# Splitting a contraction of 192 as 128 + 64 in a soft mixture of experts, and reordering the patch stage before it

## The edit

In the soft layer the contraction of 192 is split as 128 + 64 in place of 96 + 96. The 64 rows of two units that are computed alike (the two halves of the slots in phi and the logits, two experts in the first layer) are stacked on the two halves of the partitions, so that two products on 64 rows each stand next to each other in TensorE's program. The experts are written out in 16 pairs, with one piece of 128 x 2304 for both first layers and one for both second layers, four pairs deep. In the dispatch an image has three groups of slots instead of four; the third writes two half-height results, and the class rows are stored in two orders and loaded in twelve pieces. In the patch stage the sums of phi's squares stand behind the middle level instead of first, and its norms behind all gathers; the spread of the norms and the scaling of phi are moved to the start of attention, the scaling from GpSimd to VectorE. The coarse level's two gathers are stacked on partitions 0 to 47 and 64 to 111, with eight products for sixteen. The pixel level is transposed as gathered and multiplied by weights in blocks, one block for each of two images.

```diff
# patch stage
+        w0 = sb("w0", [96, 2, B * E_TOK])
...
+                phi.clear(pool)
...
-                phi.rnorms(pool)
...
+                phi.rnorms(pool)
...
+                def turn0(j):
+                    for c in range(2):
+                        mm = pe.transpose(ps[0:96, 0, c * P:(c + 1) * P],
+                                          g0[:, j, c * 8:(c + 1) * 8, :].rearrange("p g f -> p (g f)"), k.ident[:, :])
+                    mm.then_inc(tr0, 1)
+                def embed0(j):
+                    for p in range(PAIRS_):
+                        for c in range(2):
+                            mm = pe.matmul(ps[:, 2, p * P:(p + 1) * P], w0[:, c, p * P:(p + 1) * P], x0t[:, j, c, :],
+                                           start=c == 0, stop=c == 1)
+                    mm.then_inc(ym0, 1)
+                def add0(j):
+                    for p in range(PAIRS_):
+                        for q in range(2):
+                            half = slice(q * E_TOK, (q + 1) * E_TOK)
+                            mm = pe.matmul(ps[:, h_bank(j, q), p * D:(p + 1) * D], y0t[half, j, p, :], wf[half, 0, :],
+                                           start=False, stop=p == 1)
+                            if p == 1:
+                                mm.then_inc(hm, 1)
...
-                phi.column_sums(pe, 5)
                 pe.wait_ge(got2, 32)
-                for j in range(2):
-                    for b in range(B):
-                        mm = pe.transpose(ps[0:48, j, b * P:(b + 1) * P],
-                                          g2[:, j, b * 48:(b + 1) * 48], k.ident[:, :])
-                    mm.then_inc(tr2, 1)
+                for b in range(B):
+                    mm = pe.transpose(ps[0:48, 0, b * P:(b + 1) * P], g2[:, 0, b * 48:(b + 1) * 48], k.ident[:, :])
+                mm.then_inc(tr2, 1)
+                for b in range(B):
+                    mm = pe.matmul(ps[64:112, 1, b * P:(b + 1) * P], g2[:, 1, b * 48:(b + 1) * 48], k.ident[:, :],
+                                   start=True, stop=True)
+                mm.then_inc(tr2, 1)
                 pe.wait_ge(w_in, 16 * 6)
                 pe.wait_ge(xt2, 2)
-                for g in range(G_TOK):
+                for g in range(G_TOK // 2):
                     mm = pe.matmul(ps[0:E_TOK, 2, 0:64].rearrange("p (b t) -> p b t", b=B),
-                                   w2[:, g, :], x2t[:, g // 8, :, (g % 8) * 16:(g % 8 + 1) * 16],
-                                   start=g == 0, stop=g == G_TOK - 1)
+                                   w2[:, g, :], x2t[:, :, g * 16:(g + 1) * 16], start=g == 0, stop=g == G_TOK // 2 - 1)
                 mm.then_inc(ym2, 1)
...
-                pe.wait_ge(phi.ss_r, 1)
...
+                phi.column_sums(pe, 5, phi_sq)
...
-                phi.spread(pe, 0)
...
-                pe.wait_ge(by0, 1)
-                pe.wait_ge(phi.wide_r, 2)
-                turn0(0, range(PAIRS_))
-                pe.wait_ge(xt0a, 1)
-                for p in range(PAIRS_):
-                    embed0(0, p)
-                pe.wait_ge(yr0a, 1)
-                for p in range(PAIRS_):
-                    add0(0, p)
+                    for q in range(2):
+                        pe.matmul(ps[:, h_bank(j, q), 0:2 * D].rearrange("p (b d) -> p b d", b=2),
+                                  up[:, j * P:(j + 1) * P], z[:, q:q + 3:2, :], start=True, stop=False)
+                pe.wait_ge(got0a, 16 * G_TOK)
+                turn0(0)
+                pe.wait_ge(xt0, 1)
+                embed0(0)
+                pe.wait_ge(yr0, 1)
+                add0(0)
                 pe.wait_ge(k.s_attn_w, 16 * N_ATTN_W)
+                pe.wait_ge(phi.ss_r, 1)
                 shared_keys(k, pe, ksc_m, v3_m)
                 pe.wait_ge(k.s_dense, 1)
                 keep_busy(k, pe, 0, FILL_TOK)
...
-                pe.wait_ge(by0, 2)
-                pe.wait_ge(ksc_r, HC)
-                pe.wait_ge(v3_r, 1)
...
+                def level0(j):
+                    act.wait_ge(tr0, j + 1)
+                    act.activation(x0t[:, j, :, :].rearrange("p c q -> p (c q)"), ps[0:96, 0, 0:2 * P],
+                                   ACT.Copy).then_inc(xt0, 1)
+                    act.wait_ge(ym0, j + 1)
+                    act.activation(y0t[:, j, :, :].rearrange("p c q -> p (c q)"), ps[:, 2, 0:2 * P], ACT.Identity,
+                                   bias=tb[:, 0:1]).then_inc(yr0, 1)
+                phi.squares(act, phi_sq)
+                act.wait_ge(x2_zero, 1)
...
-                phi.diagonals(act)
-                phi.copy_factor(act, 0)
-                act.wait_ge(tr0, 2)
-                act.activation(x0t[:, 0, :], ps[0:48, 0, :], ACT.Copy).then_inc(xt0a, 1)
-                act.wait_ge(ym0, 2)
-                act.activation(y0t[:, 0, :], ps[0:E_TOK, 2, :], ACT.Identity, bias=tb[:, 0:1]).then_inc(yr0a, 1)
-                for p in range(PAIRS_):
-                    copy_h(0, p)
+                phi.copy_sums(act, 5)
+                level0(0)
...
# attention: GpSimd, TensorE, ScalarE, VectorE
-                scale_phi(k, pool)
...
-                norm.tensor(pe, 7, moments_known=True)
+                norm.tensor(pe, 7, moments_known=True, ahead=lambda: k.phi_norm.spread(pe, 5))
...
+                        elif c == 2:
+                            pe.wait_ge(k.s_phi_unit, 3)
...
+                k.phi_norm.diagonals(act)
...
+                k.phi_norm.scale(dve, 5)
...
# soft layer: tensors, preloads, Phi
-    k.phi = k.sb("phi", [DK, DC, ES], F32, st)
-    k.w1 = [k.sb(f"soft_w1_{r}", [DK, DC, HID], F32, st) for r in range(R)]
-    k.w2 = [k.sb(f"soft_w2_{r}", [P, HJ, D], F32, st) for r in range(R)]
+    k.phi = k.sb("phi", [P, ES + HES], F32, st)
+    k.pair_w1 = [k.sb(f"soft_pair_w1_{r}", [P, W1N], F32, st) for r in range(EARLY1)]
+    k.pair_w2 = [k.sb(f"soft_pair_w2_{r}", [P, W2N], F32, st) for r in range(EARLY2)]
...
+    for r in range(EARLY1):
+        k.preload_late += [(k.pair_w1[r][:, :], a["spair1"][r], k.s_w1[r])]
+    for r in range(EARLY2):
+        k.preload_late += [(k.pair_w2[r][:, :], a["spair2"][r], k.s_w2[r])]
...
+    def clear(self, pool):
+        pool.memset(self.halves[:, :], 0.0).then_inc(self.halves_r, 1)
+        pool.wait_ge(self.halves_r, 1)
+        for c in range(2):
+            pool.memset(self.halves[c * SB:(c + 1) * SB, c:c + 1], 1.0).then_inc(self.halves_r, 1)
+            pool.wait_ge(self.halves_r, c + 2)
...
+            pe.matmul(k.ps[:, bank, e:e + 1], sq[:, e * P:(e + 1) * P], k.ones[:, 0:1], start=e == 0, stop=False)
+        for e in range(EC // 2):
+            mm = pe.matmul(k.ps[:, bank, e:e + 5:4], sq[:, ES + e * P:ES + (e + 1) * P], self.halves[:, :],
+                           start=False, stop=e == EC // 2 - 1)
...
+    def scale(self, dve, bank):
+        k = self.k
+        dve.wait_ge(self.wide_m, 1)
+        dve.tensor_tensor(k.phi[:, 0:ES], k.phi[:, 0:ES], k.ps[:, bank:bank + 2, :].rearrange("p c n -> p (c n)"),
+                          ALU.mult).then_inc(k.s_phi_unit, 1)
         for c in range(2):
-            act.activation(self.wide[:, c * 512:(c + 1) * 512], self.k.ps[0:DK, bank + c, :],
-                           ACT.Copy).then_inc(self.wide_r, 1)
-def scale_phi(k, pool):
-    for d in range(DC):
-        pool.tensor_tensor(k.phi[:, d, :], k.phi[:, d, :], k.phi_factor[:, :], ALU.mult).then_inc(k.s_phi_unit, 1)
+            half = slice(c * SB, (c + 1) * SB)
+            dve.tensor_tensor(k.phi[half, ES:ES + HES], k.phi[half, ES:ES + HES], k.ps[half, bank + c, :],
+                              ALU.mult).then_inc(k.s_phi_unit, 1)
...
# dispatch
+                for b in range(B):
+                    sp.dma_start(dwb[:, b, :], bass.AP(tensor=cls_rows.tensor, offset=2 * ES * b,
+                                                       ap=[[0, P], [1, ES]])).then_inc(dwb_in[b], 16)
+                    for u in range(2):
+                        sp.dma_start(dwb2[u * SB:(u + 1) * SB, b, :],
+                                     bass.AP(tensor=cls_rows.tensor, offset=2 * ES * b + ES + u * HES,
+                                             ap=[[0, SB], [1, HES]])).then_inc(dwb_in[b], 16)
...
-                    for c in range(DC):
-                        at = c * P
-                        mm = pe.transpose(ps[0:DK, bank, at:at + P], k.xn[:, t, c * DK:(c + 1) * DK], k.ident[:, :])
-                    mm.then_inc(turned, 1)
+                    pe.transpose(ps[:, bank, 0:P], k.xn[:, t, 0:SA], k.ident[:, :])
+                    pe.transpose(ps[0:SB, bank, P:2 * P], k.xn[:, t, SA:D], k.ident[:, :])
+                    pe.matmul(ps[SB:P, bank, P:2 * P], k.xn[:, t, SA:D], k.ident[:, :],
+                              start=True, stop=True).then_inc(turned, 1)
...
-                        for d in range(DC):
-                            mm = pe.matmul(ps[:, 2 * (n % 2) + c, :], k.xt[:, d, t * P:(t + 1) * P],
```

(63 more changed lines are left out.)

339 lines of the change are left out of this document (142 added, 197 removed).

## What the kernel has to compute

```python
def tok(x):                       # three levels, patches of 1, 2 and 4 pixels, in Hilbert order
    for i, p in enumerate([1, 2, 4]):
        t = patches(x, p)[:, idx[i]]                 # 4096, 1024, 256 rows of 3*p*p numbers
        y[i] = t.reshape(4, -1, 16*3*p*p) @ W[i].T + b[i]   # 256, 64, 16 tokens of 64 channels
    y = concat([y[0], interp(y[1], 256), interp(y[2], 256)], -1)
    return y @ Wf.T + bf

def soft_moe(x):                  # E = 32 experts, S = 32 slots, H = 768, D = 192
    xn   = l2norm(x, axis=2)
    phin = scale * l2norm(phi, axis=0)               # phi: [192, 32, 32]
    logits = einsum("bld,des->bles", xn, phin)
    d_w = softmax(logits, -1)                        # within an expert
    c_w = softmax(logits.reshape(b, l, E*S), -1)
    slots = einsum("bld,bles->besd", xn, d_w)
    h  = gelu(einsum("besd,edh->besh", slots, w1) + b1)
    eo = einsum("besh,ehd->besd", h, w2) + b2
    return einsum("bkd,blk->bld", eo.reshape(b, E*S, d), c_w)

h = concat([cls_tok, tok(x)])
h = h + attention(layernorm(h))   # 12 heads, 196 scene tokens as further keys
h = h + soft_moe(layernorm(h))
h = h + hyena(layernorm(h));  h = h + switch_moe(layernorm(h))   # untouched
```

## Baseline

| | |
|---|---|
| median of three runs | 777.73 us (777.56 to 779.72) |
| the profiled execution's own time | 778.91 us |
| its span | 777.0 us |
| mean granted clock of TensorE | 0.969 |
| PE busy | 666.3 us, 86% of the span |
| DVE, ACT, POOL busy | 36%, 28%, 19% |
| largest group, L1394 (experts, first layer) | 90.9 us in 768 passes |
| L1405 (experts, second layer) | 67.5 us in 384 passes |
| DMA | 84.66 MB, 109 GB/s over the span |

### One profiled run, no edit

The page is one execution under the profiler, slowest core; times in us unless marked ns, Lnnn a source line. Parts: engine busy times, 40 slices in busy tenths (PEclk is TensorE's granted clock), DMA queues, the critical chain, the costliest instruction groups (busy, mean ns, idle before and its releaser), DMA issues. The chain is left out here.

```text
span 777.0 us, 11755 instructions
## 1 busy us (share of the span) xinstructions
PE 666.3 (86%) x4343; PEld 479.3 (62%) x4351; DVE 281.1 (36%) x608; ACT 219.1 (28%) x493; POOL 147.2 (19%) x214
## 2 busy tenths in 40 slices
PE   4014979999999999898999999999796999969997
PEld 4012558545454544443799999998653456628996
DVE  0000042454646445987233322235283112501221
ACT  1003322243434332432344444440151010302221
POOL 6770021010101110523000000001102520141222
PEclk9999989999999999998999999999998899988999
DMA  8308040000000000300388888830451377073660
GB/s 227 91 5 243 1 144 11 1 2 1 1 1 1 1 1 1 82 1 0 86 261 246 252 261 252 264 123 1 133 190 51 118 262 299 1 231 120 186 201 7
DMA packets 29506, 84.66 MB, mean 109 GB/s; under 512 B 7950, under 2 KB 17479, under 8 KB 28250
## 3 DMA queue, kind: packets, MB, share of 16 engines
q1 hardware_dynamic: 26794, 80.94, 33.6%
q0 software_dynamic: 2672, 3.17, 1.5%
HBM read 77.75 MB, written 7.02 MB: 109 GB/s over the span
## 5 line engine op out<-in xcount | busy, mean ns | idle before, releaser
L1394 PE MATMUL banks<-slots,soft_w 96*128 (+1 forms) x768 | 90.9, 275 | 1.1 <-PEq L1147 1.1
L1394 PEld LDWEIGHTS banks<-slots,soft_w 96*128 96x128 f32 x768 | 89.8, 192 | 1.9 <-issue 1.9
L1458 DVE TENSOR_TENSOR eo<-banks,b_rows 32x192 f32 x128 | 45.3, 354 | 105.2 <-PE banks L1405 102.2
L1443 ACT ACTIVATE hid<-banks,soft_b 128x128 f32<-128x128 f32 x192 | 55.5, 368 | 61.4 <-PE banks L1394 61.3
L1405 PE MATMUL banks<-soft_w,hid 128*128 128x192 f32 x384 | 67.5, 326 | 0.0
L879 DVE TENSOR_REDUCE nm<-banks 128x2 f32<-128x906 f32 x48 | 53.0, 1103 | 39.6 <-PE banks L676 39.6
L843 ACT ACTIVATE pt<-banks 128x1024 f32<-128x1024 f32 (+1 forms) x48 | 49.0, 1023 | 58.5 <-PE banks L702 58.5
L1405 PEld LDWEIGHTS banks<-soft_w,hid 128*128 128x128 f32 x384 | 61.7, 190 | 0.0
L676 PE MATMUL banks<-kt,qt 32*128 32x453 f32 x192 | 49.4, 590 | 6.2 <-DVE nm L879 3.8
L702 PE MATMUL banks<-qa,kt 32*128 32x256 f32 (+1 forms) x384 | 51.5, 386 | 0.0
L720 PE MATMUL banks<-pt,vt 128*32 128x257 f32 (+2 forms) x384 | 51.0, 386 | 0.4 <-ACT pt L843 0.3
(11 more groups left out here) (280 smaller groups left out, 985.5 us busy)
## 6 DMA issues: line engine op xcount, KB each, us to landing
soft_w<-in_sw SPq DMA_DIRECT2D x64, 576.0 KB, 5.3
hy_band<-in_hband SPq DMA_DIRECT2D x6, 1540.0 KB, 6.7
route_tile_wi<-in_wi SPq DMA_DIRECT2D x15, 576.0 KB
switch_wo<-in_wo SPq DMA_DIRECT2D x1, 4608.0 KB, 16.4
hy_x_spread<-x_rows SPq DMA_DIRECT2D x24, 128.5 KB, 5.1
sorted_x<-blank_rows SPq DMA_DIRECT2D x15, 193.0 KB, 4.2
route_tile_x<-sorted_x SPq DMA_DIRECT2D x15, 193.0 KB
vt<-in_vt SPq DMA_DIRECT2D x1, 2496.0 KB
```

The costliest lines, as they stand in the source:

```text
L1394: mm = pe.matmul(ps[:, 2 * (r % 2) + j // 3, (j % 3) * P:(j % 3 + 1) * P], k.w1[r][:, d, j * P:(j + 1) * P], rhs, start=d == 0, stop=d == ...
L1443: ins = act.activation(hid[:, r % 2, j, :], ps[:, 2 * (r % 2) + j // 3, (j % 3) * P:(j % 3 + 1) * P], ACT.Gelu, bias=k.b1[:, ds(i * R + r, ...
L1458: dve.tensor_tensor(eo[SL * r:SL * (r + 1), b, ds(i, 1), :].rearrange("p e d -> p (e d)"), ps[SL * b:SL * (b + 1), 4 + r, 0:D], b2[SL * r: ...
```

## A guess before measuring

It took late TensorE results to hold the early patch stage and TensorE to be nearly always busy in dispatch and experts; -14 + 1.5 - 5 - 18 = -35.5 gave 743.4, as median 742 us; own range 728 to 757, whole range under 718 to near 768.

## Timing with the edit

The kernel now needs 3.2% less time.

The changed kernel ran at a median of 753.27 us over four runs (751.28 to 756.30), the kernel before at 778.57 beside it: a ratio of 0.968, 95% interval 0.964 to 0.972. The forecast was 742, range from a little under 718 to near 768. One plain remark on the runs: over all its runs the kernel before stood at two levels, 38 runs at 776 to 783 us and 13 at 757 to 764 (median 760.7), at the same granted clock; its profile and the four runs of this ratio are of the upper one, against the lower one the four runs of the changed kernel, all that there are, would be only 7 us less, and no trace shows what makes the levels or whether the changed kernel has them.

What follows compares the result with a forecast made beforehand.

Steps and rivals of the forecast that it cites:

- Patch stage: forecast 14: Patch stage term: 14 us gained, from 16.5 + 2 - 4.5; bounds none or 38.
- I use a price of 1.5 us for a product until the gathers are over: Patch stage step: each early TensorE product costs 1.5 us while gathers run, so `up` x z starts 16.5 us earlier.
- The 30 products: Patch stage: products in the chain up to z, both upper levels; 30 x 1.5 = 45 us from 10.8.
- late results follow the products: Patch stage rival: late results follow the products, not the gathers; the stage gains nothing, 756 us; chance 0.13.
- The rival with prompt results: Patch stage rival: lateness comes from the order of first products and goes with it; 24 us more, 718; chance 0.12.
- Experts: forecast 18: Experts term: a pair takes 8.13 us instead of 9.26; sixteen pairs gain 18 us; bounds 20 gained, 3.5 lost.
- the two changes of tiling: Experts step: changes of tiling cost 0.2 us a pair, at a price of 0.1 each.
- most of the drain is hidden: Experts step: trace row shows tiling changes mostly hide the drain; full drains of 0.28 us would cost 9 us.
- Halves overlap: Dispatch and experts step: half products on different row halves overlap fully, read from paired row quarters; no-overlap rival 771, chance 0.11.
- Dispatch: forecast 5: Dispatch term: 5 us gained, VectorE becoming the bound at 13 us per two tiles; bounds 9 gained, 3 lost.
- Turning the input: Dispatch cost: plain two-pass product and two tiling changes per tile, 3.2 us in all; some 2 us lost after givebacks.
- Attention: forecast 1.5 lost: Attention start: spreading the norms before the 18 transposes loses 1.5 us; bounds 0 and 3.7.

## Afterwards

### Why the prediction came out as it did

- **Direction and range held; the gain was 25, not 36.** Two terms were mis-sized: the patch stage brought half of what was forecast and the experts three quarters. That 753 still lies in the forecast's own range (728 to 757) is in part luck, since dispatch, attention and the rest came out 3.3 us better than forecast.
- **Patch stage: forecast 14, measured 7.2 at the variance step.** The step that failed is "I use a price of 1.5 us for a product until the gathers are over". I had seen that lateness ends with the gathers, but priced it by the product, so that fewer products would end sooner. A product has no fixed price: the first transposes were prompt, the 8 coarse products took 27.8 us from their start to their copy (3.5 each), and behind the stall all run at their pace. The 30 products counted alike are 52 passes, as a plain product is two and a transpose one; at the 1.7 us a pass of the coarse products (27.8 / 16) they would not end before the stall does. And the first of them can't start at 10.8, since its gather lands at 13.33. What ends the lateness is 1.41 us times the number of gathers, and the diff changes no gather. The late copy itself came 0.8 us later than before (63.72, was 62.93). Behind it the way to the variance step shrank from 41.2 us (to 104.17 in the kernel before) to 33.2 (to 96.94): that is the moved and removed work, and it gave the 7.2 and the 0.8. The rival "late results follow the products" has the nearest time, 756, but not for its reason: the stage gained 7.2 us where it says nothing, and the experts' shortfall brought the total near it. The rival with prompt results needed a change to the gathers.
- **Experts: forecast 18, measured 13.5.** The pair takes 8.31 us and not 8.13: the three groups hold 0.39 us beyond their bare steps (2.68, 1.34 and 3.90), where 0.2 was priced for the two changes of tiling; 2.9 us over 16 pairs by 0.18 each. So a change costs some 0.2 us where 0.1 was the price from the earlier trace rows, and 0.28 would be the length of a whole pass. By the Trainium skill's rule (TensorEngine Tiling (Array Packing), Key Properties), that changing the tiling mode drains the engine, two full drains would be 0.56 a pair (an estimate, with the 0.28 us of a pass for a drain). The trace shows about two thirds of that, so the reading that most of the drain is hidden did not hold. Another 1.4 us went to a wait that I had not named: the bias rows of the second layer are now issued behind three pieces of 1152 KB, and VectorE's first addition, and with it TensorE at 382.58, waits for them. Weights never stalled: from 386 to 470 us TensorE is busy without a gap, at 284 GB/s and a share of 0.74.
- **Halves overlap**, as read from the row quarters of attention: half passes start 6 to 7 ns apart in pairs, 0.11 from pair to pair.
- **Dispatch: forecast 5, measured 6.7.** VectorE is the bound, two tiles take 13.1 us (forecast 13). Turning the input costs 0.73 us a tile (294.59 to 295.32), 3.7 more over eight tiles than the earlier trace rows, where 3.2 was forecast. From the first slot product to the experts the stretch lasts 41.1 us (322.48 to 363.6) and was 51.0 (325.7 to 376.7), 9.9 given where some 7 were forecast; ahead of it, from the first turn to the first slot product, it lost 3.2 (32.3, was 29.1) where 2 was forecast.
- **Attention: forecast 1.5 lost, measured 0.8**: the spread takes 1.88 us (100.11 to 101.99), near the 1.7 priced for the full level, and the transposes take 2.13 where they took 2.73.
- The median of 753.3 lies 2 us above the profiled execution's 751.3.

### What to carry to other kernels

Where an engine's results come late and nothing drawn explains it, price the lateness by each thing that goes on beside it, and look for the one whose price is the same in every group: here 1.41 us a gather, while the price of a product swung from 1.0 us to 3.5 (8 products from 17.00 to 44.80). Count in the units that the engine runs, here passes and not products. Work that an edit doesn't touch can set the end of a stage; a pause of 0.25 us between gathers gave more than half as much as the whole change. When a queue gets new large transfers, look at what small ones stand behind them.
